# Four reorderings in a two-step graph network kernel: a load, two logits chunks, a pair of sums and a VectorE block

**Profile.** One profiled execution on the slowest core, in us unless ns is written; L12 is line 12 of the kernel. 1 busy time (PEld: TensorE's weight loads), 2 busy tenths in 40 slices (PEclk: granted clock), 3 DMA queues, 4 the chain that ended last, 5 costly groups with the idle time before them and its releaser, 6 DMA issues.

```text
span 2745.3 us, 37561 instructions
## 1 busy us (share of the span) xinstructions
PE 2358.7 (86%) x10308; PEld 1996.2 (73%) x10308; DVE 2144.4 (78%) x5462; ACT 1849.2 (67%) x1331; POOL 1133.7 (41%) x2952
## 2 busy tenths in 40 slices
PE   6679999999999999999879699889869999999644
PEld 3567878777887777787767588778757887778534
DVE  6287777787777788777762789989989988999884
ACT  3677677677677677776605877767747777777640
POOL 0143333433333334343301455545635655555452
PEclk9889999999999999999999899999989999999877
DMA  4257657657657766756766477757657776777544
GB/s 157 69 128 179 157 154 195 170 154 181 161 154 190 182 163 161 180 158 166 196 163 206 116 200 200 197 136 193 175 144 192 190 194 188 193 200 196 122 104 112
DMA packets 692720, 458.06 MB, mean 167 GB/s; under 512 B 554656, under 2 KB 609504, under 8 KB 676000
## 3 DMA queue, kind: packets, MB, share of 16 engines
q1 hardware_dynamic: 692384, 454.64, 62.9%
HBM read 297.24 MB, written 157.29 MB: 166 GB/s over the span
## 4 chain that ended last, share of the span: by engine, by line
issue 40%; DVE 16%; POOLq 14%; PE 12%; SPq 6%; POOL 5%; DVEq 4%; DMA 3%
POOLq L451 14%; PE psA L618 9%; SPq L353 4%; DVEq L803 3%; DMA AT<-t_s 3%; DVE M L896 3%; DVE cand L903 3%; DVE E L1104 2%; DVE E L980 2%; DVE M L1097 2%; POOL thr L485 2%; PE psR L599 1%; SPq L364 1%; POOL frac L461 1%; DVE order L913 1%
## 5 line engine op out<-in xcount | busy, mean ns | idle before, releaser
L618 PE MATMUL psA<-XA,AT 128*128 128x256 f32 x4096 | 987.9, 402 | 225.1 <-DMA AT<-t_s 225.1
L618 PEld LDWEIGHTS psA<-XA,AT 128*128 128x128 f32 x4096 | 849.7, 209 | 355.0 <-DMA AT<-t_s 246.2
L719 ACT ACTIVATE sink<-E,thr 128x4096 uint8<-128x4096 f32 x192 | 712.2, 3709 | 188.0 <-POOL thr L485 113.7
L726 ACT ACTIVATE sink<-E,thr 128x4096 uint8<-128x4096 f32 x192 | 712.3, 3710 | 15.0 <-issue 0.4
L599 PE MATMUL psR<-XA,adj 128*128 128x257 f32 x2048 | 462.6, 382 | 11.6 <-DMA adj<-adj_dram 11.6
L599 PE MATMUL psR<-XB,adj 128*128 128x256 f32 x2048 | 457.5, 382 | 3.1 <-DMA adj<-adj_dram 3.1
L599 PEld LDWEIGHTS psR<-XA,adj 128*128 128x128 f32 x2048 | 389.3, 191 | 75.8 <-DMA adj<-adj_dram 16.9
L599 PEld LDWEIGHTS psR<-XB,adj 128*128 128x128 f32 x2048 | 392.9, 192 | 59.2 <-DMA adj<-adj_dram 3.5
L1104 DVE TENSOR_SCALAR_CACHE_REDUCE E<-psL 128x1024 f32<-128x1024 f32 x256 | 308.9, 1220 | 144.9 <-PE psL L579 133.7
L903 DVE MAX8 cand<-M 128x8 f32<-128x256 f32 x1040 | 352.2, 413 | 6.2 <-issue 1.5
L768 ACT ACTIVATE E<-E,negmax 128x4096 f32<-128x4096 f32 x64 | 237.2, 3706 | 161.6 <-DVE negmax L1148 161.6
(11 more groups left out here) (159 smaller groups left out, 2350.7 us busy)
## 6 DMA issues: line engine op xcount, KB each, us to landing
adj<-adj_dram SPq DMA_DIRECT2D x512, 256.0 KB, 8.5
t_s<-M SPq DMA_DIRECT2D x512, 256.0 KB, 4.1
AT<-t_s SPq DMA_DIRECT2D x512, 256.0 KB, 6.7
qt<-q_s SPq DMA_DIRECT2D x64, 128.0 KB, 9.7
XB<-x_dram SPq DMA_DIRECT2D x4, 1024.0 KB, 9.6
z_s<-z_t SPq DMA_DIRECT2D x32, 128.0 KB, 8.7
q_s<-kq_t SPq DMA_DIRECT2D x32, 128.0 KB, 8.2
v_s<-v_t SPq DMA_DIRECT2D x32, 128.0 KB, 8.0
```

Source lines behind the costliest of these rows:

```text
L618: last = nc.tensor.matmul(psA[:, 0:D], lhs[:, h, j // 2, j % 2], XA[:, jt, 0:D], start=(jt == 0), stop=(jt == NT - 1))
L719: nc.scalar.activation(sink[:], E[G % 3][:], ACT.Relu, bias=thr[p], scale=-1.0, accum_out=rsum[p])
L726: nc.scalar.activation(sink[:], E[G % 3][:], ACT.Sign, bias=thr[p], scale=-1.0, accum_out=ssum[p]).then_inc(sums_ready[role], 1)
```

**Starting point.**

| | before |
|---|---|
| time, median of 3 runs | 2742.54 us (2737.62 to 2752.24) |
| the profiled execution's own time | 2747.07 us |
| its span in the trace | 2745.3 us |
| TensorE matmuls busy | 2358.7 us (86%) |
| VectorE busy | 2144.4 us (78%) |
| ScalarE busy | 1849.2 us (67%) |
| GpSimd busy | 1133.7 us (41%) |
| mean granted TensorE clock | 0.932 |

**Task.**

```python
def _top_p_attention(X, W1, W2, W3):
    logits = (X @ W1.T @ W2.T) @ (X @ W3.T).T
    probs = softmax(logits)                 # 4096 x 4096
    # per row: keep the largest probabilities until their sum reaches 0.9
    A = probs * mask
    return A / max(A.sum(-1), 1e-12)

h = relu(layernorm(x))                      # 4096 x 256
R = (adj + eye) / rowsum                    # 4096 x 4096
Z, Xf, Xa = 0, h, h
for n in range(2):
    A = _top_p_attention(Xa, W1, W2, W3)
    Xf = R @ Xf
    Xa = A @ Xa
    Z = Z + Xf @ U1[n].T + Xa @ U2[n].T
out = x + layernorm(h + Z) * ln_g + ln_b
```

**Patch.** On SP the load of the first half of the turned tile moves ahead of a call that issues pieces. On TensorE the last two chunks of logits move from the head of a body to the end of the body before, between the two pairs of pieces that follow the attention. On ScalarE the FIRST pair of sums moves ahead of the copies of the projections. On VectorE the block that finishes z_t and kq_t moves from ahead of the second half's listing to behind the rounds.

```diff
--- before.py
+++ after.py
@@ -373,8 +373,8 @@
                     store_turned(G - 1, 0)
                     pieces(first_piece[n, b] + RING - places(n, b - 1)[3])
                     store_turned(G - 1, 1)
+                    load_turned(G - 1, 0)
                     pieces(first_piece[n, b] + RING)
-                    load_turned(G - 1, 0)
                     load_turned(G - 1, 1)
                 pieces(first_piece[n, b] + RING)
                 if n == 1 and b == -3:
@@ -661,11 +661,7 @@
             def body(n, b):
                 j = first_piece[n, b]
                 a = places(n, b)
-                if tile(b + 2):
-                    logits(n, b + 2, 2)
-                    logits(n, b + 2, 3)
-                adjacency(j, a[0])
-                adjacency(j + a[0], a[1])
+                adjacency(j, a[0] + a[1])
                 if n == 0 and has_event(b - 1):
                     project(b - 1)
                 if tile(b - 1):
@@ -680,7 +676,11 @@
                     logits(n, b + 3, 1)
                 if tile(b - 1):
                     attention(n, b - 1, 1)
-                adjacency(j + a[0] + a[1], a[2] + a[3])
+                adjacency(j + a[0] + a[1], a[2])
+                if tile(b + 3):
+                    logits(n, b + 3, 2)
+                    logits(n, b + 3, 3)
+                adjacency(j + a[0] + a[1] + a[2], a[3])
                 if n == 0 and has_event(b):
                     turn_posts(b)
 
@@ -769,6 +769,9 @@
                                          accum_out=total[q]).then_inc(exp_ready, 1)
                 if tile(b + 1):
                     powers(n, b + 1, MID)
+                if tile(b + 2):
+                    relu_sum(n, b + 2, FIRST)
+                    sign_sum(n, b + 2, FIRST)
                 if n == 0 and has_event(b - 1):
 
                     r = row(0, b - 1)
@@ -782,9 +785,6 @@
                         nc.scalar.copy(v_t[:], ps_v).then_inc(v_ready, 1)
                     if r is not None and r < NT:
                         nc.scalar.copy(XB[:, r, :], ps_y0).then_inc(y0_ready, 1)
-                if tile(b + 2):
-                    relu_sum(n, b + 2, FIRST)
-                    sign_sum(n, b + 2, FIRST)
                 r = row(n, b)
                 if r is not None and r < NT:
 
@@ -1168,6 +1168,22 @@
                     V.reciprocal(rs[:, r:r + 1], psR[:, D:W]).then_inc(scales_ready, 1)
                 if tile(b + 2):
                     guess(n, b + 2)
+                if tile(b):
+                    if G > 0:
+                        v.wait_ge(m_stored[1], 64 * G)
+                    list_below(G, 1)
+                    fence()
+                    above(G)
+                    segments(SEGS // 2, SEGS)
+                if r is not None and r >= NT:
+                    f = zf[:, (r - NT) % ZR, :]
+                    v.wait_ge(adj_used, NPC * (r + 1))
+                    v.wait_ge(z_in[(r - NT) % ZR], 16 * ((r - NT) // ZR + 1))
+                    V.scalar_tensor_tensor(f, psR[:, 0:D], rs[:, r - NT:r - NT + 1], f, ALU.mult, ALU.add).then_inc(f_done, 1)
+                if tile(b):
+                    fence()
+                    rounds()
+                    smallest_kept(p)
                 if n == 0 and tile(b - 2):
 
                     v.wait_ge(v_ready, b - 1)
@@ -1180,21 +1196,6 @@
                     V.tensor_tensor(kq_t[:, 2, :], ps_kq[:, P:2 * P], kq_t[:, 1, :].bitcast(F32),
                                     ALU.subtract).then_inc(kq_ready, 1)
                 if tile(b):
-                    if G > 0:
-                        v.wait_ge(m_stored[1], 64 * G)
-                    list_below(G, 1)
-                    fence()
-                    above(G)
-                    segments(SEGS // 2, SEGS)
-                if r is not None and r >= NT:
-                    f = zf[:, (r - NT) % ZR, :]
-                    v.wait_ge(adj_used, NPC * (r + 1))
-                    v.wait_ge(z_in[(r - NT) % ZR], 16 * ((r - NT) // ZR + 1))
-                    V.scalar_tensor_tensor(f, psR[:, 0:D], rs[:, r - NT:r - NT + 1], f, ALU.mult, ALU.add).then_inc(f_done, 1)
-                if tile(b):
-                    fence()
-                    rounds()
-                    smallest_kept(p)
                     V.scalar_tensor_tensor(ekeep, bad, 0.0, estar, ALU.is_equal, ALU.mult)
                     V.scalar_tensor_tensor(flag_a[:, 0:1], bad, OPEN, tie, ALU.mult, ALU.add)
                     fence()
```

More of the change, by code:

```diff
@@ L1170, in body @@
                     guess(n, b + 2)
[L1171 to L1181, removed]
                 if tile(b):
@@ L1197, in body @@
                     smallest_kept(p)
+                if n == 0 and tile(b - 2):
+                    v.wait_ge(v_ready, b - 1)
+                    v.wait_ge(y0_ready, min(b + 1, NT))
+                    if b - 2 > 0:
+                        v.wait_ge(z_stored, 16 * (b - 2))
+                    V.tensor_tensor(z_t[:], ps_z, XA[:, b - 2, 0:D], ALU.add).then_inc(z_ready, 1)
+                    v.wait_ge(hi_ready, b - 1)
+                    V.tensor_tensor(kq_t[A:P, 0, :], ps_kq[A:P, 0:P], kq_t[A:P, 0, :].bitcast(F32), ALU.subtract)
+                    V.tensor_tensor(kq_t[:, 2, :], ps_kq[:, P:2 * P], kq_t[:, 1, :].bitcast(F32),
+                                    ALU.subtract).then_inc(kq_ready, 1)
+                if tile(b):
                     V.scalar_tensor_tensor(ekeep, bad, 0.0, estar, ALU.is_equal, ALU.mult)
```

**Predicted.** VectorE's loop was to set the first step's pace: 27.8 + 1.9 + 3.6 + 5.1 = 38.4 us, just above TensorE's 38.0. With 0.4 for spread, 38.8 saves 31 x 1.5 = 47 of 2742.5 us: 2695 us, 2660 to 2735 8 times in 10.

**Outcome.** Run time went down by 2.8%.

The change makes the kernel 2.8% faster: 2668.77 us (median of 4 runs, 2666.18 to 2670.4) against 2745.17 us for the kernel before on the same chip. The ratio is 0.9721, with a 95% interval of 0.9692 to 0.975.

What follows compares the result with a forecast made beforehand.

Steps and rivals of the forecast that it cites:

- this wait of 4.03 us a tile: VectorE in the first step waits 4.03 us for TensorE's projections, through ScalarE's copy; the change was to remove it.
- Only the first step moves: Second step: no pieces follow the third group, so TensorE's order stays and transfers overtake nothing; moved ScalarE and VectorE blocks absent.
- The earlier load: First step: the first half of the turned tile loads ahead of two pieces; no separate saving was given.
- The earlier logits: TensorE, first step: the last two chunks come 3.56 us earlier, but the transposes then stand behind logits needing VectorE's first take.
- the ring: First step: a new loop through VectorE's take, logits, pieces, transposes and threshold, one lap summing to 38.4 us.
- VectorE's wait for the late logits: VectorE, first step: waits for the last two chunks, behind pieces and transposes, were said to help make it late.
- The size of a lap: VectorE's loop in the first step: 27.8 + 1.9 + 3.6 + 5.1, sum 38.4 us.
- The 0.4 us added for spread: Allowance on the 38.4 us lap of VectorE's loop, making 38.8 us a tile.
- 40.3 us: One first-step tile in the kernel before, (1389.9 - 140.7) / 31, from which the saving was counted.
- TensorE's own pace: First step: without the attention's 2.3 us a tile wait for the turned tile, a tile would take 38.0 us.
- The way to the other side: First step: TensorE waits for VectorE's take, GpSimd's threshold 2 us late; lap 41 us, 2764 us; slower by over 0.5%: 0.07.

**Why the prediction was right in direction and 26 us too high.**

The prediction was 2695 us, with 2660 to 2735 us as its range; 2668.77 us was measured. It expected 47 us and got 76 us.

**The main cause.** The kernel is faster because VectorE no longer waits, in the middle of each tile, for TensorE's projections and ScalarE's copies of them. With VectorE's block (the one that finishes z_t and kq_t) moved alone, nothing else changed, the kernel took 2675.85 us against 2748.57 us: 73 us, about as much as the whole change, in which the gain of the load and the cost of the logits' move nearly cancel. The end of that wait lets VectorE turn its tile earlier, so the attention's wait for the turned tile falls from 70.4 us to 41.2 us in the first step; all four moves together bring it to 13.2 us. The prediction named this wait of 4.03 us a tile and the chain from it to the attention, and that holds.

The attention's wait alone is not the 73 us. With only VectorE's block moved a tile took (1318.0 - 144.2) / 31 = 37.9 us, 2.4 us less than before. Rows of the stretch from 100 to 1300 us give 2.2 us of it. The wait for the turned tile fell by 1.1 us a tile (from 63.2 us over 28.0 tiles to 34.0 us over 29.3). The attention's own 64 matmuls a tile took 0.8 us less, as fewer of them ran slowly (241 ns of busy time each before, 228 ns then). TensorE's wait for pieces fell by 0.3 us (from 10.2 us to 1.6 us in all).

**Only the first step moves.** Right in the main: 71.9 of the span's 77.6 us are gained before the second step's first adjacency matmul. From there to the end the eight kernels profiled took 1318.6 to 1334.4 us, and the other 5.7 us (1329.1 us before, 1323.4 us after) lie within that. The reason given, that in the second step no pieces follow the third group, does not hold for its first bodies: in bodies -2 and -1 places() puts two behind it.

**The earlier load.** Named as a help and not priced. It is worth 31 to 34 us in this change (2700.08 us with the load put back alone) and 44 us without the logits' move (2667.98 against 2623.75 us). Its price in the timeline is the 1.91 us in which two pieces are issued.

**The earlier logits.** The prediction counted them both as a help to VectorE and as the source of a new ring: take, logits, two pieces, transposes, ScalarE's copy, threshold, listing, take. The ring is real, the help is not. The logits' move alone made the kernel before slower, 2755.29 us against 2744.33 us. Taking it out of the change gave 2623.75 us, so it costs 42 to 45 us there. VectorE's wait for the late logits, which the prediction blamed too, costs nothing once the wait for the copies is gone: it was 97.0 us in the faster kernel, and the attention waited 16.8 us. With the transposes ahead of the logits, which opens the ring and keeps the logits between the pieces, the kernel took 2626.55 us. So what the logits' move costs is that ring.

**The size of a lap.** The prediction added up one lap of VectorE's loop from rows of the kernel before, 38.4 us, and that was right: one lap after measures 38.2 us, from one of VectorE's listings to the next. The copies of the projections say the same of nearly the whole step. Here are those of the kernel after without the first two and the last two, and those of the kernel before without the last one:

```profile
L787 ACT COPY XB<-psP x28: 380/383/387, 229.3 to 1264.4; 128x256 f32<-128x256 f32 x28
...
L784 ACT COPY XB<-psP x31: 372/392/392, 140.7 to 1363.8; 128x256 f32<-128x256 f32 x31
```

A lap after takes (1264.4 - 229.3) / 27 = 38.3 us. What failed in the sum is two terms of the saving. The 0.4 us added for spread did not come, so the predicted 38.8 us was 0.5 us a lap too long, some 15 us in all. And the lap was set against 40.3 us, a mean over 31 laps whose last is only 26.1 us long (1363.8 to 1389.9 us) and has no logits and no pieces in it. Without that one a lap before took (1363.8 - 140.7) / 30 = 40.8 us, again 0.5 us more, some 15 us. Together they cover the 29 us between the 47 us expected and the 76 us measured. The mean of 37.7 us after lies below 38.3 us for the same reason: its last two laps are 31.4 and 22.2 us long, with no logits in either.

**TensorE's own pace.** The prediction put it at 38.0 us, by taking the wait of 2.3 us a tile from 40.3 us. That was too high: without the ring a tile took 36.2 to 36.4 us on the same kind of mean. One reason is that matmuls behind a wait ran slowly. In the kernel before, an attention half without and one with a wait ahead of it:

```profile
632.52 7.09 PE L618 MATMUL psA<-XA,AT 128*128 128x256 f32 x32
...
675.35 9.70 PE L618 MATMUL psA<-XA,AT 128*128 128x256 f32 x32 [4.89 <-DMA AT<-t_s]
```

After 4.89 us of idling the same 32 matmuls took 9.70 us in place of 7.09 us, so this wait cost 7.5 us, not 4.9 us. Over 100 to 1300 us the attention's matmuls kept TensorE busy for 432.3 / 1791 us = 241 ns each before and 416.0 / 1874 us = 222 ns each after; at 64 a tile that is 1.2 us. With the ring above it, the wrong pace did not enter the predicted sum, but it hid that the change left another 42 to 45 us.

**The way to the other side.** The prediction's rival was a lap of 41 us, with GpSimd's threshold 2 us late. It did not come, a lap was 38.3 us. VectorE did wait for the threshold, 136.7 / 31 = 4.4 us a tile, but that time lies inside the ring: in one lap after, the listing began 5.1 us after the transposes, as the sum had it. In the laps seen the instructions of GpSimd between ScalarE's power and the threshold took 0.19 to 0.29 us each. A tile of 40.5 us came only with the logits' move alone (2755.29 us), where VectorE's wait for the copies lay in the lap too, 2.1 us a tile.

**What to carry to other kernels.**

When an in-order engine is made to do something earlier, list what now stands behind it and what that lets go on other engines: two logits chunks that nobody needed early put a wait for VectorE ahead of transposes on which VectorE's own next threshold hangs. A wait in the middle of an engine that is not the bottleneck is worth removing where its end is what feeds the bottleneck, here 73 us by moving one block past work that was ready. Price the parts of a bundle apart, since here three moves were worth 121 us, and the fourth took 42 to 45 us back.

**What the hardware showed that was not expected.**

A wait of TensorE cost more than its length. In the half of the attention that began at 675.35 us, after 4.89 us of standing idle for the turned tile, the nine matmuls that started up to 679 us took 634 to 796 ns each, and the granted clock was 0.50 there, the lower of its two levels (1.2 GHz). From 681 to 685 us it was 1.00, the upper level (2.4 GHz), as over the half at 632.52 us, whose matmuls took 377 to 381 ns each. Over 100 to 1300 us the granted clock was 0.95 before and 0.98 after. The Trainium skill says in "TensorE: Matmul & The Clock Gate", section "HAM oscillation — how this bites in real kernels", that waits for a DMA inside a matmul loop let the clock fall, and the two attention halves above agree: 9.70 us after the wait, 7.09 us without.
